# Causal attention on one NeuronCore: the turns of the group outputs by TensorE replaced by a trip through DRAM

## The chip, the core and the metric

The kernel runs on one core of a Trainium2 chip. Five engines of that core work side by side, each on its own instructions in their order: PE (TensorE), DVE (VectorE), ACT (ScalarE), POOL (GpSimd) and SP (SyncE, which here only issues DMAs). They meet through semaphores. The metric is device microseconds of one execution. Three runs of the kernel before gave 1410.13, 1410.52 and 1412.04 us, median 1410.52.

## The reference

Four layers follow each other on x (16 batches of 512 tokens by 128 features): a gated attention, a channel mix, a causal attention of 16 heads and a soft mixture of experts. Each adds its normalized output to x. The change is in the third:

```python
q, k = _apply_rope(split_heads(x @ Wq.T)), _apply_rope(split_heads(x @ Wk.T))
v = split_heads(x @ Wv.T)                                 # 16 heads of 8 features
scores = einsum('bhtd,bhsd->bhts', q, k) * scale          # causal mask: -inf above the diagonal
attn = softmax(scores, axis=-1)
out = einsum('bhts,bhsd->bhtd', attn, v)
return merge_heads(out) @ Wo.T
```

## The kernel before

`causal_attention` works as a software pipeline over batches. In step `s` it takes the exponentials of batch `s`, prepares q and k of `g = s + 2`, finds the row maxima of `m = s + 1` and finishes `p = s - 1`. A step has 20 slots (`SLOTS`); each engine runs its own `step` function, in which every task stands at a written slot `n`, so the order of an engine's instructions is fixed by hand.

In slot `n` PE computes score products of `s` (L1216), products for the maxima of `m` (L1230, masks L1250) and a piece of the product with v (`attend`, L1270). ACT takes two exponentials (L1130), POOL zeroes what lies above the diagonal (`keep_causal`, L1083), DVE reduces the maxima (L944 to L949). PE may only write the next scores when ACT has read those of the slot before, and the next products for maxima when DVE has reduced those of two slots before. These 20 slots make up a step; other tasks stand between them, on the bank of PSUM called `shared`. `SHARED` lists them by slot for PE.

The four heads of a group leave `attend` feature-major: for each head 32 rows, of which 8 are features and row `DH` is the softmax sum (v has a column of ones). Before, ACT copies them to `oT` (`take_group`, L1147), PE turns them token-major (`natural`, L1301, four 128x128 transposes), DVE takes the reciprocals of the sums and scales the heads (`normal_group`, L984 and L988), and when all four groups of a batch are done, PE turns the whole back (`oT`, L1361), ACT copies it to `o_T` (L1174), and PE multiplies with Wo (`out`, L1367, slot 11). ACT copies the result to `y` (L1181), DVE and POOL normalize it to `z`, and POOL adds it to x (L1106).

Beside this runs the preparation of q and k: PE multiplies (`q` in slot 1, `k` in slot 6, L1343), DVE multiplies with cos and sin (L970, L977), SP sends the sin part through a turn of partitions (`turn`, L871), POOL adds (`add_rotated`, L1054, slots 4 and 9) and splits into three bf16 parts with ACT (`take_rest` L1064 and L1069, `take_part` L1139), and SP lays the parts out in DRAM (`lay_out`, L884) and loads them as stacks (`load_stacks`, L893). POOL also takes the reciprocal root for the layer norm of a later batch (`take_rstd`, `take_shift`, slot 11).

`finish_attention` lays the last two steps among the first parts of the mixture (`second`, `third`), since DVE, POOL and PE have free time there.

## Time and profile before

| | |
|---|---|
| median of three runs | 1410.52 us |
| profiled execution | 1408.64 us, span 1406.9 us |
| busy PE, DVE, ACT, POOL | 1286.4, 1114.4, 833.1, 642.9 us |
| attention steps with rotated q and k (0 to 13) | about 410 to 885 us of the span |
| last steps, laid among the mixture's start | about 885 to 992 us |
| DMA | 71.13 MB in the data queue, all issued by SP |

The span is what the trace covers; 1.7 us lie around it. Rows give the start in us from the span's start, then the duration. An engine whose busy time is short of a stretch waited there, and "idle before <- releaser" names what ended the wait. Busy times of PE overlap a little between neighbours, so a piece of PE work is best read from one start to the next.

### The profile page before, as it was taken

The numbers are of one execution on the slowest core, as the hardware profiler recorded it, in microseconds if no ns is written. First come the engines' busy times: TensorE is split into PE (matmuls) and PEld (weight loads), VectorE is DVE, ScalarE is ACT, GpSimd is POOL, SyncE is SP. The second block draws the span as 40 slices with busy tenths as digits, with TensorE's granted clock in tenths as the row PEclk, the third lists the DMA queues.
The fourth block names the chain that finished last, engine by engine and source line by source line (L and its number), as shares of the span: only waits on it lengthen the run. The fifth ranks groups of instructions, "written<-read, shape, count | busy, mean of one in ns | idle before, by whom it ended". The sixth has DMA issues, their size and how long they took to land.

```text
span 1406.9 us, 30109 instructions
## 1 busy us (share of the span) xinstructions
PE 1286.4 (91%) x10596; PEld 781.8 (56%) x10596; DVE 1114.4 (79%) x3149; ACT 833.1 (59%) x1540; POOL 642.9 (46%) x954
## 2 busy tenths in 40 slices
PE   4989899876879999999999999986899999999997
PEld 2666666654544455454444545442566667667675
DVE  5899998765878999999999999863677777777763
ACT  3444444554448888888888888774345444454443
POOL 3444554555635666666666666443222223223211
PEclk9999999999879999999999999998899999999999
DMA  6000000003213333333333333200000000000000
GB/s 201 16 1 1 0 1 1 3 8 98 68 47 107 107 107 107 108 108 107 111 107 110 113 114 105 86 3 1 1 8 9 16 8 16 9 8 16 9 16 15
DMA packets 61303, 73.03 MB, mean 52 GB/s; under 512 B 5540, under 2 KB 50020, under 8 KB 61156
## 3 DMA queue, kind: packets, MB, share of 16 engines
q1 hardware_dynamic: 61156, 71.13, 17.3%
q8 instruction: 85, 1.39, 0.4%
q14 instruction: 62, 0.51, 0.1%
HBM read 32.77 MB, written 29.36 MB: 44 GB/s over the span
## 4 chain that ended last, share of the span: by engine, by line
PE 72%; DVE 11%; issue 5%; POOL 4%; ACT 3%; DMA 3%; SPq 1%; POOLq 0%; DVEq 0%; ACTq 0%
PE ps L1270 9%; PE ps L1216 6%; PE ps L526 5%; PE ps L1762 4%; PE ps L1810 4%; PE ps L1800 4%; PE ps L1698 4%; PE ps L1788 4%; PE ps L1230 3%; DVE att_stacks L266 3%; PE ps L1711 3%; DMA att_prep<-att_prep 3%; PE ps L503 2%; PE ps L1343 2%; PE ps L513 2%
## 5 line engine op out<-in xcount | busy, mean ns | idle before, releaser
L1130 ACT ACTIVATE att_e<-ps 128x512 f32<-128x512 f32 x640 | 349.1, 602 | 63.8 <-PE ps L1216 59.1
L1083 POOL TENSOR_SCALAR_AFFINE_SELECT att_e<-att_e 128x512 f32<-128x512 f32 (+1 forms) x320 | 174.8, 547 | 205.4 <-ACT att_e L1130 196.6
L1216 PE MATMUL ps<-att_stacks 50*128 50x384 bf16 (+3 forms) x1024 | 215.4, 305 | 14.6 <-ACT att_e L1130 10.6
L1230 PE MATMUL ps<-att_stacks 48*128 48x384 bf16 (+3 forms) x1024 | 209.2, 304 | 9.1 <-DVE att_top L947 3.9
L1270 PE MATMUL ps<-att_e,att_v 128*32 128x256 f32 (+2 forms) x2560 | 208.4, 398 | 7.4 <-POOL att_e L1083 5.8
L944 DVE TENSOR_REDUCE att_top<-ps 128x2 f32<-128x1024 f32 x128 | 155.1, 1215 | 25.5 <-PE ps L1250 23.8
L1216 PEld LDWEIGHTS ps<-att_stacks 50*128 50x128 bf16 x1024 | 70.0, 94 | 164.6 <-issue 71.4
L946 DVE TENSOR_REDUCE att_top<-ps 128x2 f32<-128x768 f32 x128 | 121.6, 950 | 13.0 <-PE ps L1250 11.4
L1472 DVE TENSOR_REDUCE moe_top<-ps 128x1 f32<-128x512 f32 x128 | 84.4, 681 | 13.2 <-PE ps L1691 13.0
L1250 PEld LDWEIGHTS ps<-att_future_bf 64*128 64x128 bf16 x1280 | 73.8, 96 | 23.4 <-issue 1.3
L1250 PE MATMUL ps<-att_future_bf 64*128 64x128 bf16 (+1 forms) x1280 | 83.0, 206 | 0.0
L1634 ACT ACTIVATE att_stacks<-ps 128x512 f32<-128x512 f32 x64 | 38.2, 597 | 71.7 <-PE ps L1704 71.7
L949 DVE TENSOR_REDUCE att_top<-ps 128x4 f32<-128x1024 f32 x64 | 77.6, 1213 | 0.4 <-PE ps L1250 0.2
L1230 PEld LDWEIGHTS ps<-att_stacks 48*128 48x128 bf16 x1024 | 68.7, 95 | 13.4 <-DVE att_top L947 4.1
L526 PE MATMUL ps<-att_stacks 128*128 128x512 f32 (+3 forms) x256 | 73.4, 441 | 2.4 <-ACT att_stacks L456 2.4
L1270 PEld LDWEIGHTS ps<-att_e,att_v 128*32 128x32 f32 x2560 | 51.4, 108 | 41.2 <-issue 9.4
L236 POOL TENSOR_TENSOR moe_ln_y_shifted<-moe_ln_y_moments,eps 128x4 f32<-128x4 f32 x16 | 3.2, 200 | 148.3 <-DVE moe_ln_y_moments L228 148.3
L1698 PE MATMUL ps<-att_prep 128*128 128x512 f32 x128 | 67.0, 627 | 0.2
L526 PEld LDWEIGHTS ps<-att_stacks 128*128 128x128 f32 x256 | 44.5, 194 | 35.3 <-issue 26.1
L1762 PE MATMUL ps<-att_prep,att_stacks 128*128 128x129 f32 x512 | 64.1, 278 | 0.0
L1800 PEld LDWEIGHTS ps<-w,att_stacks 128*128 128x128 f32 x512 | 59.7, 192 | 7.7 <-issue 7.7
L1492 DVE TENSOR_SCALAR att_stacks<-ps,moe_top 128x512 f32<-128x512 f32 x64 | 47.9, 749 | 19.1 <-PE ps L1698 18.9
(197 smaller groups left out, 2922.8 us busy)
## 6 DMA issues: line engine op xcount, KB each, us to landing
att_stacks<-att_laid_out SPq DMA_DIRECT2D x128, 192.0 KB
att_laid_out<-att_prep SPq DMA_DIRECT2D x32, 384.0 KB, 2.9
att_prep<-att_prep SPq DMA_DIRECT2D x64, 128.0 KB, 2.4
att_laid_out<-att_prep SPq DMA_DIRECT2D x32, 256.0 KB, 3.0
x<-in_x SPq DMA_DIRECT2D x16, 256.0 KB, 3.0
att_laid_out<-att_prep SPq DMA_DIRECT2D x32, 128.0 KB, 2.9
out<-x SPq DMA_DIRECT2D x16, 256.0 KB, 2.3
att_stacks<-att_top_row SPq DMA_DIRECT2D x64, 8.0 KB
```

Of the source, the lines that this page charges most:

```text
L526: last = nc.tensor.matmul(ps[:, BK_ATTN + j, kt * P:N], value[:, u, kt, j * P:j * P + P], prob[:, bank, at:at + width(kt)], start=i == 0, ...
L944: r = nc.vector.reduce_max(top[:, 3, h:h + 2], banks, AXX)
L946: nc.vector.reduce_max(top[:, 2, h:h + 2], banks[:, :, 0:3 * P], AXX)
L1083: nc.gpsimd.affine_select(blocks, blocks, pattern, ALU.is_ge, 0.0, 0, -1).then_inc(causal_ok, 1)
L1130: nc.scalar.activation(e[:, j, i * N:i * N + N], ps[:, BK_SCORE + i, :], ACT.Exp, scale=DH ** -0.5).then_inc(exp_ok, 1)
L1216: last = nc.tensor.matmul(ps[:, BK_SCORE + i, c:c + N - tile * P], k_stack[rows, u, pair, tile * P:tile * P + P], q_stack[rows, u, pair, t ...
L1230: nc.tensor.matmul(top_bank(n, i)[:, c:c + (qt + 1) * P], q_stack[rows, u, head // 2, qt * P:qt * P + P], k_stack[rows, u, head // 2, 0:(q ...
L1250: last = nc.tensor.matmul(out, future_picks[rows, k, :], keys, start=False, stop=k == 1, skip_group_check=True)
L1270: last = nc.tensor.matmul(ps[32 * h:32 * h + 32, BK_ATTN, start:end], v[:, u, tile, group * GH + h, :], src, start=piece == 0, stop=tile = ...
L1698: nc.tensor.matmul(ps[:, BK_LOGIT + i % 2, :], tokenT[:, u, i * P:i * P + P], slotT[:, :], start=True, stop=False, skip_group_check=True). ...
L1762: last = nc.tensor.matmul(wide(e), weight[:, t, e * P:e * P + P], token[:, u, t, :], start=t == 0 and e == 2 * j, stop=t == T - 1, skip_gr ...
L1800: last = nc.tensor.matmul(ps[:, BK_T + half, e % 2 * D:e % 2 * D + D], hiddenT[:, j, e * P:e * P + P], w2[:, j, :], start=j == 0 and e % 2 ...
```

## The change

PE no longer turns outputs: the four `natural` tasks and `oT` leave `SHARED`, and with them `normal_group` on DVE and the copy to `o_T` on ACT. Instead SP stores every group as it stands (`store_group`, 256 KB, four per batch), and when the fourth is stored it loads the 16 rows of sums as a 128x64 tile and the features straight as `o_T` (`load_heads`). DVE takes all reciprocals of a batch in one instruction (`invert_sums`, slot 7), SP stores them (`store_rsums`) and loads them back, every row eight times, as `scale` (`load_scale`), and POOL multiplies `o_T` with it (`scale_heads`, slot 12). `out` moves from slot 11 to 13, and what follows it moves back by two slots; the addition to x moves to slot 1 of the next step, and a step `B + 1` is added for the last one.

```diff
-SHARED = ((0, "aT", 2), (1, "q", 2), (3, "natural_late", -1), (4, "top_late", 0), (5, "oT", -1), (6, "k", 2),
-          (8, "natural_0", 0), (11, "out", -1), (13, "natural_1", 0), (14, "top_early", 1), (16, "v", 1),
-          (18, "natural_2", 0))
+SHARED = ((0, "aT", 2), (1, "q", 2), (4, "top_late", 0), (6, "k", 2), (13, "out", -1), (15, "top_early", 1),
+          (17, "v", 1))
...
+                def store_group(b, group):
+
+                    sp.wait_ge(oT_ok, GROUPS * b + group + 1)
+                    if group == 0 and b >= 2:
+                        sp.wait_ge(sums_in, 16 * (b - 1))
+                        sp.wait_ge(o_in, 16 * (b - 1))
+                    sp.dma_start(o_laid[b % 2, group * GH:(group + 1) * GH].rearrange("h c n -> (h c) n"),
+                                 oT[:, :]).then_inc(group_out, 16)
+
+                def load_heads(b):
+
+                    sp.wait_ge(group_out, 16 * GROUPS * (b + 1))
+                    upto(sp, rsums_ok, b)
+                    sp.dma_start(sums[:, :], o_laid[b % 2, :, DH, :]).then_inc(sums_in, 16)
+                    upto(sp, out_mm, b)
+                    sp.dma_start(o_T[:, :], o_laid[b % 2, :, 0:DH, :]).then_inc(o_in, 16)
+
+                def store_rsums(b):
+
+                    sp.wait_ge(rsums_ok, b + 1)
+                    upto(sp, scale_in, 16 * b)
+                    sp.dma_start(rsums_laid.rearrange("h (k j) -> (h k) j", k=DH), rsums[:, :]).then_inc(rsums_out, 16)
+
+                def load_scale(b):
+
+                    sp.wait_ge(rsums_out, 16 * (b + 1))
+                    upto(sp, o_T_ok, b)
+                    sp.dma_start(scale[:, :], rsums_laid.unsqueeze(1).broadcast_to([NH, DH, N])).then_inc(scale_in, 16)
...
+                def invert_sums(b):
+
+                    dve.wait_ge(sums_in, 16 * (b + 1))
+                    upto(dve, rsums_out, 16 * b)
+                    nc.vector.reciprocal(rsums[:, :], sums[:, :]).then_inc(rsums_ok, 1)
...
-                        if live(p) and n == 3:
-                            normal_group(p, 3)
-                        for group, slot in enumerate((8, 13, 18)):
-                            if live(s) and n == slot:
-                                normal_group(s, group)
+                        if live(p) and n == 7:
+                            invert_sums(p)
...
-                        if live(p) and n == 12:
+                        if live(p) and n == 14:
                             dve.wait_ge(y_ok, p + 1)
                             take_stats(core, ln_y, lambda t: y[:, t, :])
...
+                def scale_heads(b):
+
+                    pool.wait_ge(o_in, 16 * (b + 1))
+                    pool.wait_ge(scale_in, 16 * (b + 1))
+                    nc.gpsimd.tensor_tensor(o_T[:, :], o_T[:, :], scale[:, :], ALU.mult).then_inc(o_T_ok, 1)
...
+                        if live(p) and n == 12:
+                            scale_heads(p)
...
-                    upto(act, natural_mm, k)
+                    upto(act, group_out, 16 * k)
                     nc.scalar.copy(oT[:, :], ps[:, BK_ATTN, :]).then_inc(oT_ok, 1)
```

On PE, around slot 13 of a middle step (L1270 before and L1312 now are `attend`; L1308 is `top_rows`). Before:

```order
L1270 MATMUL ps<-att_e,att_v 32x256 [waits att_causal_ok,att_oT_ok]
L1270 MATMUL ps<-att_e,att_v 32x256 x3
L1301 MATMUL ps<-ident,att_o_groupT 128x128 [waits att_oT_ok,att_y_ok]
L1301 MATMUL ps<-ident,att_o_groupT 128x128 x3
L1216 MATMUL ps<-att_stacks 128x256 [waits att_exp_ok,att_top_ok]
```

Now, at the same place:

```order
L1312 MATMUL ps<-att_e,att_v 32x256 [waits att_causal_ok,att_oT_ok]
L1312 MATMUL ps<-att_e,att_v 32x256 x3
L1387 MATMUL ps<-Wo_T,att_o_T 128x128 [waits att_o_T_ok,att_rope_ok]
L1387 MATMUL ps<-Wo_T,att_o_T 128x128 x3
L1258 MATMUL ps<-att_stacks 128x256 [waits att_exp_ok,att_top_ok]
```

`out` stands where `natural_1` stood, and waits for `o_T_ok`, which POOL now gives. Nothing else of PE can pass it.

On POOL, slots 10 to 14 of a middle step (L1083 before and L1121 now are `keep_causal`). Before:

```order
L1064 TENSOR_TENSOR att_prep<-att_prep 128x512 [waits att_rest_last_ok,att_part_ok]
L1083 AFFINE_SELECT att_e<-att_e 128x2x128 [waits att_exp_ok]
L236 TENSOR_TENSOR att_ln_x_shifted<-att_ln_x_moments,eps 128x4 [waits att_ln_x_moments_done,att_a_ok]
L240 TENSOR_TENSOR att_ln_x_rstd<-att_ln_x_shifted,minus_half 128x4 [waits att_ln_x_shifted_done]
L247 TENSOR_TENSOR att_ln_x_minus_mean<-att_ln_x_moments,minus_one 128x4
L251 TENSOR_TENSOR att_ln_x_shift<-att_ln_x_minus_mean,att_ln_x_rstd 128x4 [waits att_ln_x_rstd_done,att_ln_x_shifted_done]
L1083 AFFINE_SELECT att_e<-att_e 128x2x256 [waits att_exp_ok] x2
L1069 TENSOR_TENSOR att_prep<-att_prep 128x512 [waits att_k_laid_in,att_rest_ok,att_part_ok]
```

Now:

```order
L1102 TENSOR_TENSOR att_prep<-att_prep 128x512 [waits att_rest_last_ok,att_part_ok]
L1121 AFFINE_SELECT att_e<-att_e 128x2x128 [waits att_exp_ok]
L236 TENSOR_TENSOR att_ln_x_shifted<-att_ln_x_moments,eps 128x4 [waits att_ln_x_moments_done,att_a_ok]
L240 TENSOR_TENSOR att_ln_x_rstd<-att_ln_x_shifted,minus_half 128x4 [waits att_ln_x_shifted_done]
L247 TENSOR_TENSOR att_ln_x_minus_mean<-att_ln_x_moments,minus_one 128x4
L251 TENSOR_TENSOR att_ln_x_shift<-att_ln_x_minus_mean,att_ln_x_rstd 128x4 [waits att_ln_x_rstd_done,att_ln_x_shifted_done]
L1121 AFFINE_SELECT att_e<-att_e 128x2x256 [waits att_exp_ok]
L1127 TENSOR_TENSOR att_o_T<-att_o_T,att_o_scale 128x512 [waits att_scale_in,att_o_in]
L1121 AFFINE_SELECT att_e<-att_e 128x2x256 [waits att_exp_ok]
L1107 TENSOR_TENSOR att_prep<-att_prep 128x512 [waits att_k_laid_in,att_rest_ok,att_part_ok]
```

`scale_heads` (L1127) stands behind the two additions, the layer norm's numbers and the select of slot 12, and ahead of the select of slot 13.

On SP, slots 7 to 10 (L871 before and L873 now are `turn`, L884 and L886 `lay_out`). Before:

```order
L871 DMA att_prep<-att_prep 64x512 [waits att_rope_ok]
L871 DMA att_prep<-att_prep 64x512
L884 DMA att_laid_out<-att_prep 128x3x512 [waits att_part_ok]
L884 DMA att_laid_out<-att_prep 128x2x512 [waits att_part_ok]
L884 DMA att_laid_out<-att_prep 128x512 [waits att_rest_last_ok]
L884 DMA att_laid_out<-att_prep 128x3x512 [waits att_part_ok]
```

Now:

```order
L911 DMA att_sums<-att_o_laid 128x1x64 [waits att_rsums_ok,att_group_out]
L913 DMA att_o_T<-att_o_laid 128x1x512 [waits att_out_mm]
L873 DMA att_prep<-att_prep 64x512 [waits att_rope_ok]
L873 DMA att_prep<-att_prep 64x512
L886 DMA att_laid_out<-att_prep 128x3x512 [waits att_part_ok]
L919 DMA att_rsums_laid<-att_rsums 128x64 [waits att_scale_in,att_rsums_ok]
L904 DMA att_o_laid<-att_o_groupT 128x512 [waits att_o_in,att_sums_in,att_oT_ok]
L886 DMA att_laid_out<-att_prep 128x2x512 [waits att_part_ok]
L886 DMA att_laid_out<-att_prep 128x512 [waits att_rest_last_ok]
L925 DMA att_o_scale<-att_rsums_laid 128x1x512 [waits att_o_T_ok,att_rsums_out]
L886 DMA att_laid_out<-att_prep 128x3x512 [waits att_part_ok]
```

The sums and `o_T` are loaded ahead of the second `turn`, and the reciprocals go out and come back between the `lay_out`s.

## Rows read from the trace of the kernel before

**Rows 1.** Windows of one step: us, then PE, PEld, DVE, ACT, POOL, PEclk, DMA

```profile
594.69:606.01 11.32, 11.03 (x142) 5.44 (x141) 10.50 (x22) 9.50 (x20) 9.34 (x15) 1.00 0.47 147
606.01:629.21 23.20, 23.09 (x284) 11.91 (x281) 22.28 (x43) 19.73 (x40) 12.47 (x20) 1.00 0.31 90
```

**Rows 2.** Timeline of PE, the same step: start, us, instruction

```profile
601.73 1.16 PE L1367 MATMUL ps<-Wo_T,att_o_T 128*128 128x128 f32 x8
...
606.01 0.66 PE L1301 MATMUL ps<-ident,att_o_groupT 128*128 128x128 f32 x4
...
626.55 0.66 PE L1361 MATMUL ps<-ident,att_o 128*128 128x128 f32 x4
627.14 0.39 PE L1216 MATMUL ps<-att_stacks 50*128 50x512 bf16 x1
...
628.15 1.12 PE L1343 MATMUL ps<-att_prep,Wk_T 128*128 128x512 f32 x2
629.21 0.23 PE L1216 MATMUL ps<-att_stacks 50*128 50x128 bf16 x1
```

**Rows 3.** Timeline of POOL, slots 8 to 12 of the same step

```profile
597.89 0.64 POOL L1083 TENSOR_SCALAR_AFFINE_SELECT att_e<-att_e 128x512 f32<-128x512 f32 x1 [0.82 <-ACT att_e L1130]
...
600.54 1.27 POOL L1054 TENSOR_TENSOR att_prep<-att_prep 128x512 f32<-128x512 f32 x1 [0.18 <-issue]
...
602.54 1.16 POOL L1064 TENSOR_TENSOR att_prep<-att_prep 128x512 f32<-128x512 f32 x1 [0.37 <-ACT att_prep L1139]
...
605.74 0.65 POOL L1083 TENSOR_SCALAR_AFFINE_SELECT att_e<-att_e 128x512 f32<-128x512 f32 x1
```

**Rows 4.** Timeline of ACT: exponentials of slots 11 and 12

```profile
602.37 1.08 ACT L1130 ACTIVATE att_e<-ps 128x512 f32<-128x512 f32 x2
...
603.80 1.11 ACT L1130 ACTIVATE att_e<-ps 128x512 f32<-128x512 f32 x2
```

**Rows 5.** Timeline of DVE: sin product of k, a reduction, statistics of y

```profile
596.66 0.68 DVE L977 TENSOR_TENSOR att_prep<-ps,sin 128x512 f32<-128x512 f32 x1
...
602.14 1.21 DVE L944 TENSOR_REDUCE att_top<-ps 128x2 f32<-128x1024 f32 x1
...
605.14 0.86 DVE L212 BATCH_NORM_STATS2 att_ln_y_stats<-att_y 128x6 f32<-128x128 f32 x4
```

**Rows 6.** DVE's normalizing of groups, and a short reciprocal: duration ns min/median/max

```profile
L984 DVE RECIPROCAL att_o_rsum<-ps x64: 224/246/258, 423.2 to 971.5; 128x16 f32<-128x16 f32 x64
L988 DVE TENSOR_TENSOR att_o<-ps,att_o_rsum x64: 290/291/293, 423.5 to 971.8; 128x128 f32<-128x128 f32 x64
...
L1519 DVE RECIPROCAL moe_slot_rsum<-ps x32: 150/169/171, 1002.6 to 1385.1; 128x2 f32<-128x2 f32 x32
```

**Rows 7.** DMAs of `lay_out`: issue ns min/median/max, then time to landing

```profile
L884 SPq DMA_DIRECT2D att_laid_out<-att_prep x96: 332/488/1702, 317.2 to 887.2; - x96
...
DMA to landing us min/median/max: 1.7/2.9/4.5
```

**Rows 8.** Timeline of PE in the last steps: a wait for POOL

```profile
935.68 1.08 PE L1270 MATMUL ps<-att_e,att_v 128*32 128x256 f32 x8 [2.03 <-POOL att_e L1083]
```

**Rows 9.** Windows behind waits of PE, columns as in rows 1

```profile
880.70:884.00 3.30, 1.96 (x24) 0.83 (x26) 1.11 (x1) 3.27 (x7) 1.92 (x4) 1.00 0.47 155
884.00:887.50 3.50, 3.50 (x31) 1.95 (x27) 2.57 (x8) 2.16 (x5) 2.36 (x3) 0.51 0.55 179
...
935.30:942.00 6.70, 6.32 (x40) 2.39 (x41) 3.81 (x14) 2.75 (x5) 2.57 (x5) 0.50 0.00 1
```

**Rows 10.** Timeline of the attention's end, all engines

```profile
970.06 0.59 ACT L1147 COPY att_o_groupT<-ps 128x512 f32<-128x512 f32 x1 [1.61 <-PE ps L1270]
...
973.16 0.66 PE L1729 MATMUL ps<-ident,att_prep 128*128 128x128 f32 x4 [0.34 <-DVE att_prep L1581]
...
981.74 1.91 PE L1367 MATMUL ps<-Wo_T,att_o_T 128*128 128x128 f32 x8
...
988.43 0.84 DVE L212 BATCH_NORM_STATS2 att_ln_y_stats<-att_y 128x6 f32<-128x128 f32 x4
```

More of the change, by code:

```diff
@@ L788, in causal_attention @@
         e = L.sb("e", [P, 5, 2 * N])
-        oT = L.sb("o_groupT", [P, N])
-        o_rsum = L.sb("o_rsum", [P, T, GH])
-        o, o_T = L.sb("o", [P, T, NH, DH]), L.sb("o_T", [P, N])
+        oT, o_T = L.sb("o_groupT", [P, N]), L.sb("o_T", [P, N])
+        sums, rsums = L.sb("sums", [P, NH * N // P]), L.sb("rsums", [P, NH * N // P])
+        scale = L.sb("o_scale", [P, N])
+        o_laid = nc.dram_tensor("att_o_laid", [2, GROUPS * GH, 32, N], F32).ap()
+        rsums_laid = nc.dram_tensor("att_rsums_laid", [NH, N], F32).ap()
         y, z = L.sb("y", [P, T, D]), L.sb("z", [P, T, D])
@@ L900, in step @@
                     if live(s):
                         load_top_row(s, 1, u)
+                    if live(p):
+                        load_heads(p)
                     if live(g):
                         turn(g, 1)
+                        lay_out(g, 0, 0, u)
+                    if live(p):
+                        store_rsums(p)
+                    if live(s):
+                        store_group(s, 0)
                     if live(g):
-                        for part in range(PARTS):
+                        for part in range(1, PARTS):
@@ L906, in step @@
                             lay_out(g, 0, part, u)
+                    if live(p):
+                        load_scale(p)
+                    if live(g):
                         lay_out(g, 1, 0, u)
@@ L1089, in step @@
                             keep_causal(s, n)
+                        if live(done) and n == 1:
+                            pool.wait_ge(z_ok, 2 * done + 2)
+                            pool.sem_inc(core.tick, 1)
+                            nc.gpsimd.tensor_tensor(x[:, done, :, :], x[:, done, :, :], z[:, :, :],
+                                                    ALU.add).then_inc(x_ok, 1)
+                        if live(p) and n == 12:
+                            scale_heads(p)
                         if live(g):
@@ L1170, in step @@
                             take_top_rows(s, 1)
-                        if live(p) and n == 5:
-                            act.wait_ge(o_T_mm, p + 1)
-                            upto(act, out_mm, p)
-                            nc.scalar.copy(o_T[:, :], shared).then_inc(o_T_ok, 1)
                         for group, slot in enumerate((7, 12, 17)):
@@ L1177, in step @@
                                 take_group(s, group)
-                        if live(p) and n == 11:
+                        if live(p) and n == 13:
                             act.wait_ge(out_mm, p + 1)
@@ L1288, in use_shared @@
                         pe.wait_ge(v_ok, b + 1)
-                    elif name == "oT":
-                        pe.wait_ge(o_T_ok, b + 1)
-                    elif name == "out":
+                    else:
                         pe.wait_ge(y_ok, b + 1)
-                    else:
-                        group = 3 if name == "natural_late" else int(name[-1])
-                        pe.wait_ge(o_ok, GROUPS * b + group + 1)
-                def natural(b, group):
-                    pe.wait_ge(oT_ok, GROUPS * b + group + 1)
-                    for t in range(T):
-                        last = nc.tensor.transpose(shared_td[:, t, :], oT[:, t * P:t * P + P], core.ident[:, :])
-                    last.then_inc(natural_mm, 1)
                 def top_rows(b, half):
@@ L1353, in step @@
                                 top_rows(m, 0)
-                            elif task == "natural_late":
-                                natural(p, 3)
-                            elif task.startswith("natural"):
-                                natural(s, int(task[-1]))
-                            elif task == "oT":
-                                pe.wait_ge(o_ok, GROUPS * p + GROUPS)
-                                for t in range(T):
-                                    last = nc.tensor.transpose(shared_td[:, t, :], o[:, t, :, :].rearrange(
-                                        "p h d -> p (h d)"), core.ident[:, :])
-                                last.then_inc(o_T_mm, 1)
                             elif task == "out":
@@ L1848, in finish_attention @@
     step(B, 0, range(6, 20))
+    step(B + 1, 1, range(0, 2))
     remainder()
```

52 lines of the change are left out of this document (22 added, 30 removed).

## The prediction, made before the changed kernel ran

> **What bounds the kernel now.** The page's busy line, in the table above, only says that PE and DVE are the busy engines; the 40 slices show attention as the stretch in which both are nearly full. So the next view is the windows of one step, cut at two points that the argument needs: the end of `k` on PE (slot 6) and the end of PE's slot 13. In the second window the reader is to see PE busy 23.09 of 23.20 us and DVE 22.28; in the first 11.03 and 10.50 of 11.32 [rows 1]. A step takes 34.52 us, from one end of `k`, the cut at 594.69, to the next, where after its 1.06 us the score product follows at 629.21 [rows 2]. PE is the bound, DVE is 1.7 us per step behind it, so PE work that goes is worth its time only until DVE, or something that PE waits for, is late.
>
> The third view is POOL's timeline between those cuts, because the change puts a task there for which PE waits. With t = 0 at the end of `k`: the select of slot 8 starts at 597.89 (t = 3.20), the addition for `k` at 600.54 (5.85), the select of slot 12 ends at 605.74 + 0.65 = 606.39 (11.70), and in between POOL waits only 0.18 and 0.37 us [rows 3]. PE ends slot 13 at 606.01 (11.32), ahead of POOL [rows 2]. POOL has nothing to do for 12.7 us of the step [rows 1], and yet here it is full.
>
> **The change part by part.**
>
> PE loses five blocks of four transposes per step. One takes 0.59 us from its start to the next instruction (626.55 to 627.14) [rows 2]; five are 2.95. If PE were the only bound, 14 steps would give 41 us.
>
> POOL gets `scale_heads` behind the select of slot 12. The nearest row is the addition of the same shape, 1.27 us [rows 3]. POOL's chain cannot start earlier: the select of slot 8 waits for exponentials whose scores PE writes after `k`, and the addition for the sin product of DVE, which ends at 596.66 + 0.68 (t = 2.65) [rows 5], and its DMA; the split then waits for ACT's cast of the sum. None of this contains a turn. So `out` cannot start before 11.70 + 1.27 + some 0.1 for the signal: t = 13.05.
>
> When would PE be there? ACT takes the exponentials of slot 11 only after that cast, from 602.37 to 603.45, and those of slot 12 end at 604.91; without the copy of `y` between them, 0.46 us earlier, at 604.45 (t = 9.8) [rows 4]. PE needs them for slot 13, which ended 1.10 us behind them (606.01) and would now end at 605.55 (t = 10.9). So PE stands for about 2.2 us in front of `out`, with all later scores, and DVE and ACT behind them, waiting too. Slot 14 starts at 13.05 + 1.1 = 14.15 (the 1.16 of `out` in the row overlaps its successor a little); before, it started at 11.32 + 0.59 = 11.91. The first part of a step gets 2.24 us longer.
>
> The second part, from slot 14 to the end of the next `k`, loses four of the five blocks: 23.20 - 0.59 is 22.61 before, 22.61 - 3 x 0.59 = 20.84 after, and PE has 0.11 us of idle there at most to give back [rows 1]. That is 1.77 us shorter. The step comes to 14.15 + 20.84 = 34.99 us, 0.47 longer, with PE at full speed; 0.36 is the floor.
>
> DVE may add to that. In the second part it loses three of the four normalizings, 3 x (0.246 + 0.291) = 1.6 [rows 6]; one reduction, 1.21, moves ahead of the stall, and the statistics of y, 0.86, move into it from slot 12 to 14 [rows 5]: 22.28 - 1.6 - 1.2 + 0.86 = 20.3. It can begin when PE has written the products of slot 14, some 0.8 us into it (an estimate, half of a slot of 34.52 / 20), so it ends 0.3 late, and a late sin product delays the next addition. I take 0.25 of a range from 0 to 0.5: a step of 35.2, 0.7 longer. The new reciprocal of 128x64 is between the 0.246 of 16 elements [rows 6] and four times that; on the slope from 2 elements (0.169) to 16 it is 0.51. DVE has time for it while PE stands, so it costs nothing; without the stall it would count in full.
>
> Then the clock. After a wait of 2.03 us [rows 8] the granted clock is 0.50, the lower of its two levels (1.2 of 2.4 GHz), for 6.7 us; in another stretch, in which PE was busy 1.96 of 3.30 us, 0.51 follows for 3.5 us [rows 9]. A stall of 2.2 us in every step resembles these. At half clock PE does in 3.4 us what takes 1.7, and it is the bound right behind the stall; the 0.25 that DVE was late is absorbed. A step with one such stretch is 2.2 us longer (0.47 + 1.7), with 6.7 us 3.8. Before such a stretch PE was idle elsewhere too, here it is full otherwise, so I take it for two steps of three: 2.2 x 2/3 + 0.7 / 3 = 1.7 per step.
>
> The Trainium skill, "TensorE: Matmul & The Clock Gate" (Part 1: The HAM clock gate), says that the slow rate is the default and that activity releases it, which speaks against trading PE work for a wait. By that rule taken for every stall, the cost would be 2.2 in all 13 steps and the time 6 us above mine; the two stretches above agree with it, and no row here shows a stall amid full slots.
>
> The transfers. SP issues eight more DMAs per step beside 22, about 0.49 us each [rows 7]: 15 of 34.5 us. After the sin product (t = 2.65) come two `turn`s, one `lay_out` and the store of the reciprocals, issued by 4.8; it lands 2.9 later by the median of `lay_out`, `load_scale` follows and lands by 11.1, ahead of the 11.70 at which POOL asks. With the shortest landing, 1.7, it is 8.7; with the longest, 4.5, 14.3, which is 2.6 late [rows 7]. I take the median and no cost. Behind `load_scale` SP holds the `lay_out`s of k and the stacks of the next step, which have 12 slots. DVE's wait for the sums holds all reductions behind it, but the fourth group is copied in slot 2 and asked for in slot 7, five slots or 8.6 us later, and a store and a load take 5.8. A group's buffer also has five slots until it is needed again. 1.6 MB more per step is 47 GB/s on top of 147 at a DMA share of 0.47 [rows 1]. ACT loses a copy of 0.59, as the one in [rows 10]; it is hidden, since ACT is not the bound.
>
> The ends. Step 0 has no `p`, so no stall, and is some 2 us shorter; step 14 has no q and k, so POOL is freer, 1.3 shorter (2.95 less a wait of 1.2 for the select and the scaling, and its DVE bound); step 15 some 1. At the very end the group's last copy starts at 970.06 and the mixture's first transposes wait until 973.16 behind the turns [rows 10]: these start 3.0 us earlier. But `invert_sums` now stands on DVE where the statistics of y stood, at 988.43 [rows 10], thus at 985.4, and only then follow the reciprocal 0.5, issue 0.4, store 2.9, issue 0.5, load 2.9, scaling 1.27, `out` 1.91 at the low clock [rows 10] and the copy 0.6: statistics at 996.4, not 988.43. Nothing of the mixture on DVE can pass it, so 8 us; with landings of 1.7 and 4.5 it is 5.6 to 11.2. For the part of it in which the mixture's PE work catches up I take 7.
>
> Sum: 13 stalled steps (1 to 13) x 1.7 = 22.1; ends -2 - 1.3 - 1 + 7 = +2.7; together 24.8. On the profiled execution's 1408.64 that is 1433.4. This execution was 1.9 below the median of the runs, so the median comes to 1435.
>
> **The rivals.**
>
> B: the stall without the clock. If the granted clock stays at 1.00, 13 steps x 0.36 to 0.97 is 5 to 13 and with the ends 7 to 15: 1417 to 1426, say 1421. For it speaks that PE is full right before and after; against it [rows 8, 9].
>
> C: the scale comes late. If the two hops through DRAM take 4.5 us each, POOL asks 2.6 us before it is there; decided from 11.70 on. Each step is then 2.6 longer on top: 34 more, 1469, or 1452 if it happens in half of the steps. Against it: the median row is 0.6 us early. For it: the stores add to a window with a share of 0.47.
>
> D, the other side: POOL reaches `scale_heads` before PE reaches `out`. It decides where POOL's chain ends 2.2 us earlier in relation to PE, by t = 10.9, for instance because PE is slowed in slots 7 to 13 by DVE. Then DVE is the bound: 32.78 busy [rows 1] less 4 x 0.537 plus 0.51 is 31.1, with its present 1.7 of waits 32.9; 32 in the middle, 2.5 less than now, 13 x 2.5 = 33, with the ends 30: 1380. Against it speaks that all that precedes `scale_heads` on POOL hangs on the end of `k`, not on the turns.
>
> E: a wash, where stall and saving cancel and early steps pay for the end: 1408 to 1413.
>
> **How the numbers follow.** Main forecast 0.50, B 0.20, C 0.10, D 0.11, E 0.09. About 0.2% (2.8 us) is what a measurement of this kernel can tell from no change. Slower: the main forecast, B and C, 0.80; no change E, 0.09; faster D, 0.11. The range leaves out D and the worst of C: 1408 to 1458. The main case alone spans 1428 (low clock in one step of three) to 1443 (6.7 us of it in half of the steps).
>
> **What would show it.** PE idle in front of the multiplication with Wo in slot 13, released by POOL's multiplication, 1.5 to 3 us in 13 steps; POOL with no idle from the addition for `k` to that multiplication; steps of 35 to 38 us; granted clock under 1.00 in the attention's windows; statistics of the last y near 996 plus the shift of the steps. The forecast is wrong if the multiplication with Wo never waits, if steps are under 34.5 us, or if the wait is ended by a DMA rather than by POOL.

## The result, and the profile after

The changed kernel takes 1456.26 us (median of 4 runs, 1451.02 to 1460.28) against 1410.33 of the kernel before beside it: ratio 1.034, 95% interval 1.031 to 1.037. It is slower, as forecast, but by 46 us where 25 were forecast. The profiled execution is 1452.57 us, span 1450.7, so 43.9 above the one of before. (In what follows the medians of before beside the runs are 1406 to 1410 us; ratios are to these.)

Where the 43.9 us are, by the ends of `k` on PE: that of step 0 comes 4.7 us earlier and the period behind it is 1.2 shorter (-5.9); the twelve regular periods take 38.10 us each, not 34.77 (+40.0); from the last `k` to the end of the span it is 544.2, not 534.5 (+9.7). Windows of one step after, cut at two ends of `k` and at the start of `out`, columns as in [rows 1]:

```profile
715.21:728.35 13.14, 9.93 (x129) 4.21 (x129) 11.15 (x19) 9.85 (x20) 10.92 (x17) 0.88 0.71 213
728.35:753.26 24.91, 23.80 (x273) 12.31 (x273) 19.93 (x40) 19.37 (x38) 11.93 (x19) 0.92 0.36 105
```

In the first part PE idles 3.2 us, in the second 1.1; before it was 0.29 and 0.11 [rows 1]. The granted clock is below 1.00 in both. PE in this step: two gaps, one for ACT's exponentials at slot 12 and one for the scaling, then `out` at half clock (2.05 us, before 1.16 [rows 2]):

```profile
721.60 0.42 PE L1312 MATMUL ps<-att_e,att_v 128*32 128x128 f32 x8
723.71 0.21 PE L1258 MATMUL ps<-att_stacks 50*128 50x128 bf16 x1 [1.69 <-ACT att_e L1176]
...
728.35 2.05 PE L1387 MATMUL ps<-Wo_T,att_o_T 128*128 128x128 f32 x8 [1.30 <-POOL att_o_T L1127]
```

POOL in the same step, against [rows 3]. From the addition for `k` to the scaling it never rests longer than 0.37 us, and four instructions (1.7 us, to 726.33) prepare the layer norm of a later batch ahead of the scaling:

```profile
721.14 1.27 POOL L1092 TENSOR_TENSOR att_prep<-att_prep 128x512 f32<-128x512 f32 x1 [0.39 <-issue]
722.37 0.41 POOL L1121 TENSOR_SCALAR_AFFINE_SELECT att_e<-att_e 128x256 f32<-128x256 f32 x1
723.15 1.15 POOL L1102 TENSOR_TENSOR att_prep<-att_prep 128x512 f32<-128x512 f32 x1 [0.37 <-ACT att_prep L1185]
724.25 0.40 POOL L1121 TENSOR_SCALAR_AFFINE_SELECT att_e<-att_e 128x256 f32<-128x256 f32 x1
724.63 0.20 POOL L236 TENSOR_TENSOR att_ln_x_shifted<-att_ln_x_moments,eps 128x4 f32<-128x4 f32 x1
724.91 1.03 POOL L240 TENSOR_TENSOR att_ln_x_rstd<-att_ln_x_shifted,minus_half 128x4 f32<-128x4 f32 x1
...
726.33 0.64 POOL L1121 TENSOR_SCALAR_AFFINE_SELECT att_e<-att_e 128x512 f32<-128x512 f32 x1
726.94 1.26 POOL L1127 TENSOR_TENSOR att_o_T<-att_o_T,att_o_scale 128x512 f32<-128x512 f32 x1
```

Who ended the idle time in front of the scaling, and who waited for it, over all 16 batches (13.1 of the 28.9 us and 3.7 of the 3.9 us belong to the last batch):

```profile
  DMA att_o_scale<-att_rsums_laid: 3.9, 2
  ACT att_e L1176: 0.8, 1
who waited for it (us, times):
  PE ps L1387: 28.9, 15
```

The end, DVE: the reciprocal of the last batch stands behind the mixture's statistics, and the row statistics of the last y come 126.63 us after the last `k` (906.58); before, 115.94 (988.43 [rows 10] less 872.49):

```profile
1023.76 0.28 DVE L228 BATCH_NORM_AGGREGATE moe_ln_x_moments<-moe_ln_x_stats 128x2 f32<-128x6 f32 x3
1023.96 0.52 DVE L1031 RECIPROCAL att_rsums<-att_sums 128x64 f32<-128x64 f32 x1
1033.21 0.88 DVE L212 BATCH_NORM_STATS2 att_ln_y_stats<-att_y 128x6 f32<-128x128 f32 x4 [8.73 <-ACT att_y L1223]
```

### The profile page after: what moved, and what is told of

It reads as the page before. It is cut to its first block, busy times and chain, and to the rows that moved or that the text cites. A ratio compares the mean times of both kernels' runs of the same rounds, so it can differ in the third digit from the quotient of the medians.

```text
span 1450.7 us, 29466 instructions
## 1 busy us (share of the span) xinstructions
PE 1269.7 (88%) x10276; PEld 759.4 (52%) x10276; DVE 1090.7 (75%) x3037; ACT 831.9 (57%) x1524; POOL 660.1 (46%) x970
## 3 DMA queue, kind: packets, MB, share of 16 engines
q1 hardware_dynamic: 79588, 97.36, 22.1%
## 4 chain that ended last, share of the span: by engine, by line
PE 55%; DVE 23%; issue 7%; POOL 7%; DMA 4%; ACT 3%; SPq 1%; POOLq 0%; DVEq 0%; ACTq 0%
PE ps L526 5%; PE ps L1782 4%; PE ps L1718 4%; PE ps L1830 4%; PE ps L1820 4%; PE ps L1808 4%; DVE att_top L994 4%; PE ps L1312 3%; DVE att_top L992 3%; PE ps L1258 3%; DVE att_stacks L266 3%; PE ps L1731 3%; PE ps L503 2%; DMA att_prep<-att_prep 2%; PE ps L513 2%
## 5 line engine op out<-in xcount | busy, mean ns | idle before, releaser
L1121 POOL TENSOR_SCALAR_AFFINE_SELECT att_e<-att_e 128x512 f32<-128x512 f32 (+1 forms) x320 | 173.5, 545 | 214.4 <-ACT att_e L1176 212.9
L1258 PE MATMUL ps<-att_stacks 50*128 50x512 bf16 (+3 forms) x1024 | 228.8, 319 | 48.1 <-ACT att_e L1176 29.7
L1272 PE MATMUL ps<-att_stacks 48*128 48x384 bf16 (+3 forms) x1024 | 222.1, 317 | 8.6 <-DVE att_top L995 3.4
L1312 PE MATMUL ps<-att_e,att_v 128*32 128x256 f32 (+2 forms) x2560 | 219.6, 418 | 8.2 <-POOL att_e L1121 6.6
L1292 PEld LDWEIGHTS ps<-att_future_bf 64*128 64x128 bf16 x1280 | 77.8, 100 | 25.0 <-issue 4.5
L1292 PE MATMUL ps<-att_future_bf 64*128 64x128 bf16 (+1 forms) x1280 | 86.4, 213 | 0.0
L1312 PEld LDWEIGHTS ps<-att_e,att_v 128*32 128x32 f32 x2560 | 52.5, 111 | 43.7 <-issue 12.5
L1808 PE MATMUL ps<-att_stacks,w 128*128 128x512 f32 x128 | 61.3, 602 | 0.5 <-ACT att_stacks L1684 0.5
```

The lines of the kernel that those rows point to most:

```text
L1121: nc.gpsimd.affine_select(blocks, blocks, pattern, ALU.is_ge, 0.0, 0, -1).then_inc(causal_ok, 1)
L1258: last = nc.tensor.matmul(ps[:, BK_SCORE + i, c:c + N - tile * P], k_stack[rows, u, pair, tile * P:tile * P + P], q_stack[rows, u, pair, t ...
L1272: nc.tensor.matmul(top_bank(n, i)[:, c:c + (qt + 1) * P], q_stack[rows, u, head // 2, qt * P:qt * P + P], k_stack[rows, u, head // 2, 0:(q ...
L1292: last = nc.tensor.matmul(out, future_picks[rows, k, :], keys, start=False, stop=k == 1, skip_group_check=True)
L1312: last = nc.tensor.matmul(ps[32 * h:32 * h + 32, BK_ATTN, start:end], v[:, u, tile, group * GH + h, :], src, start=piece == 0, stop=tile = ...
L1808: nc.tensor.matmul(ps[:, BK_LOGIT + j % 2, :], w1[:, j * P:j * P + P], slot_inT[:, :], start=True, stop=True).then_inc(hidden_mm, 1)
```

## The experiments

"Step" is the mean of the 12 regular periods from `k` to `k` in the profiled execution. The expectations speak of six theories: (1) the wait at `out` and the half clock around it; (2) the trips through DRAM slow the step; (3) ACT and DVE are held up, in their order, behind `out`; (4) `k`'s own chain leaves a second gap at slot 12; (5) a slot lasts as long as its fullest engine, so the slots are the unit; (6) POOL's queue between slots 9 and 13 holds up `out`.

| run | edit to the changed kernel | us | ratio, 95% interval | step us |
|---|---|---|---|---|
| (before) | | 1410.3 | | 34.77 |
| (after) | none | 1456.3 | 1.034 (1.031 to 1.037) | 38.10 |
| e1_warm | useless matmuls ahead of `out` | 1459.1 | 1.035 (1.031 to 1.038) | 38.21 |
| e2_nowait | `out` does not wait for POOL | 1424.1 | 1.009 (1.006 to 1.013) | 36.38 |
| e3_notrips | no DRAM trips | 1444.2 | 1.025 (1.022 to 1.027) | 38.12 |
| e4_late | `out` at slot 15 | 1434.2 | 1.017 (1.014 to 1.020) | 36.54 |
| e5_pad | useless transposes at slots 8, 11 | 1452.2 | 1.032 (1.028 to 1.036) | 38.02 |
| e6_k5 | `k` at slot 5 | 1447.9 | 1.028 (1.024 to 1.032) | 38.13 |
| e7_late_cast | e4, k's additions and casts later | 1420.1 | 1.009 (1.006 to 1.012) | 35.63 |
| e8_late_k5 | e4 and e6 | 1424.2 | 1.012 (1.008 to 1.016) | 36.09 |
| e9_v9 | `v` at slot 9 | 1444.7 | 1.027 (1.024 to 1.030) | 37.38 |
| e10_spread | e4, e9, layer-norm numbers at POOL's slot 9, ACT's normalizations at 11 and 16 | 1431.5 | 1.018 (1.016 to 1.020) | 35.96 |
| e11_spread_tail | e10 and e12 | 1432.0 | 1.017 (1.014 to 1.021) | 36.12 |
| e12_tail | last reciprocal ahead of the maxima | 1456.3 | 1.036 (1.033 to 1.039) | 38.10 |
| e13_num | layer-norm numbers behind the scaling, ACT's first normalizations at 16 | 1429.3 | 1.015 (1.013 to 1.018) | 36.33 |
| e14_num_v9 | e13 and e9 | 1432.0 | 1.018 (1.015 to 1.022) | 36.52 |
| e15_spread2 | e10 with the numbers at 14, both normalizations at 16 | 1410.3 | 1.001 (0.999 to 1.003) | 34.77 |
| e16_hook | last reciprocal between two maxima | 1447.3 | 1.028 (1.026 to 1.031) | 37.85 |
| e17_spread2_hook | e15 and e16 | 1403.1 | 0.995 (0.994 to 0.997) | 34.80 |

**The transfers (e3).** Every store and load of the change is left out; POOL multiplies constant tiles.

```diff
-                    pool.wait_ge(o_in, 16 * (b + 1))
-                    pool.wait_ge(scale_in, 16 * (b + 1))
+                    pool.wait_ge(rsums_ok, b + 1)
+                    upto(pool, out_mm, b)
...
```

> All DRAM trips of the change are gone (no stores of group outputs, no loads of heads, sums and scale); GpSimd multiplies constant tiles at the same place and the output waits for it, so attention's own result is left out of the output. Theory 1: the wait for GpSimd remains (scale at 11.7 us after k, behind its layer-norm numbers): k to k 37-38 us, 1435-1455 us. Theory 2: the step falls to about the time before, 1400-1415.

The step stays at 38.12: the 1.6 MB more per batch cost nothing there, as the prediction took it. From the last `k` to the end it is 535.1 us, against 544.2 with the trips and 534.5 before: they cost 9 us in the last batch. This run also has a step without any half clock, windows as above:

```profile
526.65:540.08 13.43, 9.29 (x130) 4.04 (x129) 11.41 (x19) 9.82 (x19) 10.88 (x17) 1.00 0.46 143
540.08:563.57 23.49, 22.34 (x272) 11.10 (x273) 19.93 (x40) 19.25 (x38) 12.09 (x19) 1.00 0.28 79
```

So at full clock a step takes 36.92 us; e16, which leaves these steps as they are, has one too, of 36.94. Less 1.1 for `out`, the second part is 22.39 long: the forecast had 20.84. Two steps of the changed kernel itself, of 37.31 and 37.19 us, have their half clock ahead of `out` alone, and from `out` to the next `k` they take 23.5 us as here.

**The clock (e1, e5, e8).** e1 fills the wait with two products like `q`; e5 puts transposes of the identity at slots 8 and 11.

```diff
                             elif task == "out":
+                                for _ in range(2):
+                                    nc.tensor.matmul(shared, w_q[:, :], aT[:, u, :], start=True, stop=True)
```

> The changed kernel with two 128x512 q-like matmuls into the free shared bank just before the output matmul's wait; their result is overwritten. They fill about 2.1 us of the 2.2 us for which TensorE waits for GpSimd there, so the stall stays and only TensorE's idleness in it goes. Theory 1 (the stall costs about 0.5 us a step net, the half clock around it 3.0): the granted clock in the steps rises to 1.0, k to k falls from 38.1 to 35.0-35.5 us, 1415-1425 us in all. Theory 2 (the DRAM trips slow the second part of the step): no change, 1450-1458. Theory 3 (ScalarE and VectorE held up in order behind the output, not the clock): 1450-1460 with the clock back at 1.0.

```diff
+                        if live(g) and n in (8, 11):
+                            pe.wait_ge(rope_ok, 4 * g + 4)
+                            for t in range(T * (1 if n == 8 else 2)):
+                                nc.tensor.transpose(shared_td[:, t % T, :], core.ident[:, :], core.ident[:, :])
```

> The changed kernel with useless transposes of the identity into the free shared bank where before.py had work between k and slot 12: four at slot 8 (0.6 us) and eight at slot 11 (1.2 us); their result is overwritten. Theory 4 (what the second gap comes from: k's own chain - rotation, DMA turn, GpSimd's addition, ScalarE's cast at slot 10 - ends a fixed 7.2 us after k, and the removed tensor work at slots 8 and 11 had covered ScalarE's wait for it): the wait of the scores at slot 12 for ScalarE goes from about 1.7 us to under 0.4, the output is reached at 12.6-13 us as its heads come, the clock stays at full, k to k 35-35.8, 1412-1428 us, although 1.8 us of work is added a step. Theory 1 (only the wait at the output counts) and theory 2 (the trips): 1450-1480, no gain from added work.

Neither did what the theory that it was made for said (e5's 1452 lies where theories 1 and 2 had it). In e1 the half clock still comes in each step (54 us of it in 13 steps; in the changed kernel 78), the gap at slot 12 is left, and the fill ends late: `out` starts 14.2 to 17.1 us after `k`. So e1 does not price the clock. In e5 the scores' wait for ACT falls from 18.3 to 8.6 us in ten steps, but the wait at `out` grows from 10.8 to 17.0: POOL comes to the scaling as before (12.07 us after `k` on the mean of twelve steps; in the changed kernel 12.01), and PE, with less of the wait at slot 12 and of the half clock, is at `out` 0.7 us earlier (11.59; 12.27). e8 has no half clock in these steps at all. Windows of ten steps, of before, after and e8, one fence each:

```profile
520.00:880.00 360.00, 353.21 (x4354) 179.50 (x4347) 338.99 (x658) 302.11 (x599) 225.52 (x340) 1.00 0.37 107
```

```profile
520.00:880.00 360.00, 317.77 (x3804) 152.46 (x3798) 298.89 (x543) 278.39 (x543) 218.98 (x326) 0.93 0.47 144
```

```profile
520.00:880.00 360.00, 318.58 (x4000) 150.58 (x3998) 310.67 (x568) 288.64 (x570) 226.38 (x340) 1.00 0.50 150
```

With the clock at 1.00 and no wait at `out`, e8's step is 36.09, still 1.3 above before, and PE is idle 41 of 360 us, DVE 49: neither is full. The clock is a part, and not the one that is missing here.

**The wait at `out` (e2, e6, e13).** e2 lets POOL scale into a tile that nobody reads; e6 moves `k`; e13 moves the layer-norm numbers on POOL.

```diff
-                                pe.wait_ge(o_T_ok, p + 1)
+                                pe.wait_ge(o_in, 16 * (p + 1))
...
```

> The output matmul waits only for the loaded heads; GpSimd scales at the same place, but into a tile that nobody reads, so the division by the softmax sums is left out of the result. All DMAs, instructions and their order stay. Theory 1: no stall at the output, full clock, k to k 33-34.8 us, 1385-1412 us. Theory 2: 1440-1455, since every transfer is still there. Theory 3: like theory 1, since the output comes in time, but by the waits of ScalarE and VectorE alone: the clock may stay low.

```diff
-SHARED = (... (4, "top_late", 0), (6, "k", 2), ...
+SHARED = (... (3, "top_late", 0), (5, "k", 2), ...
...
```

> The changed kernel with k's matmul at slot 5 in place of 6 and the late top rows at slot 3 in place of 4 (slot 5 and slot 3 were left empty by the change), VectorE's and ScalarE's parts of the two with them; nothing is left out. All that hangs on k, the cast at slot 10 and GpSimd's scaling at slot 12, then starts about 1.7 us earlier against TensorE's slots. Theory 4: both gaps shrink under 0.6 us, full clock in most steps, k to k 32.5-34.5, 1375-1412 us. Theory 1: 1395-1420. Theory 2: 1440-1456, unchanged.

```diff
-                        if live(l) and n == 11:
+                        if live(l) and n == 14:
                             upto(pool, a_ok, T * l)
                             take_rstd(core, pool, ln_x, l)
...
```

> The changed kernel with GpSimd's layer-norm numbers at slot 14 in place of 11, behind the scaling of the heads, and ScalarE's first two normalizations at 16 in place of 15; nothing is left out. Theory 6 (GpSimd's queue between slots 9 and 13, 7.4 us long against TensorE's 5.6, gates the output): 1.9 us of it gone, the output stands at 12.0-12.6 us after k in place of 13.1, bounded by the landing of the scale at about 11.1, TensorE's wait there falls from about 1.6 to under 0.8, k to k 35.5-37, 1415-1441 us. If k's chain or the DRAM trips gate it: 13.0-13.1 us after k as before, 1450-1457 us.

Without the wait 32 us go (e2; 1424 us, where 1412 at most was expected: something else is left). e6 missed the ranges of theories 4 and 1 (its 1448 is in that of theory 2, which e3 rules out), and is the more telling: with `k` a slot earlier, `out` mostly comes 14.2 us after `k` instead of 13.1, so hardly earlier against the slots. POOL in e6 shows why: the addition for `k` now has its data, and starts right behind the select of slot 9, which had to wait for POOL's own work:

```profile
718.07 0.64 POOL L1121 TENSOR_SCALAR_AFFINE_SELECT att_e<-att_e 128x512 f32<-128x512 f32 x1 [0.79 <-ACT att_e L1176]
718.67 1.16 POOL L1107 TENSOR_TENSOR att_prep<-att_prep 128x512 bf16<-128x512 f32 x1
719.78 0.63 POOL L1121 TENSOR_SCALAR_AFFINE_SELECT att_e<-att_e 128x512 f32<-128x512 f32 x1
720.39 1.27 POOL L1092 TENSOR_TENSOR att_prep<-att_prep 128x512 f32<-128x512 f32 x1
```

e13 gives 27 us, and both its time and its step are in the ranges expected. With the numbers out of the way `out` starts 12.3 to 13.7 us after `k`, and five times in these ten steps POOL now waits for the scale to land. One of them:

```profile
598.32 0.64 POOL L1121 TENSOR_SCALAR_AFFINE_SELECT att_e<-att_e 128x512 f32<-128x512 f32 x1 [0.76 <-ACT att_e L1176]
599.34 1.26 POOL L1127 TENSOR_TENSOR att_o_T<-att_o_T,att_o_scale 128x512 f32<-128x512 f32 x1 [0.39 <-DMA att_o_scale<-att_rsums_laid]
```

**The slots (e4, e7 to e10, e14, e15).** The stretch of slot n is taken here from the last mask product of its unit on PE to that of the next, so that it holds the slot's task. Means of nine steps, in us, the sum over all 20 slots:

| slot | before | after | e9 | e13 | e17 |
|---|---|---|---|---|---|
| 3, 5, 18, 19 | 7.31 | 5.80 | 5.81 | 5.80 | 6.18 |
| 9 | 1.35 | 1.46 | 2.34 | 1.46 | 2.26 |
| 11 | 2.68 | 3.14 | 2.28 | 3.11 | 2.26 |
| 13 | 1.91 | 4.84 | 4.87 | 4.27 | 1.62 |
| 15 | 1.50 | 1.69 | 1.87 | 1.70 | 2.57 |
| 16 | 2.11 | 2.25 | 2.25 | 1.48 | 1.52 |
| 17 | 1.51 | 2.32 | 1.23 | 2.32 | 1.73 |
| all 20 | 34.83 | 38.05 | 37.79 | 36.65 | 34.79 |

```diff
-SHARED = (... (6, "k", 2), (13, "out", -1), (15, "top_early", 1), ...
+SHARED = (... (6, "k", 2), (13, "top_early", 1), (15, "out", -1), ...
...
```

> The output matmul goes from slot 13 to 15 (the early top rows take 13), its copy, the row statistics, the normalization and the addition to x each two slots later; nothing is left out. TensorE comes to the output at about 14.4 us after k, the scaled heads are there at 12.95. Theory 1: no stall, full clock, k to k about 33-34.8 us, 1385-1415 us. Theory 2: 1440-1455. Theory 3: 1420-1440, since the order of the copy and the statistics costs as before, only later.

```diff
-                            for w, slots_of in enumerate(((4, 6, 8), (9, 10, 13))):
+                            for w, slots_of in enumerate(((4, 6, 8), (10, 11, 14))):
...
```

> The run with the output at slot 15, and with GpSimd's addition of k at slot 10 (was 9), its rests at 11 and 14 (10 and 13), ScalarE's casts of k at 11 and 14 (10 and 13); nothing is left out. Theory 4: ScalarE no longer waits 2 us at slot 10, so the scores at slot 12 or 13 wait under 1 us, k to k 33-35 us against 36.4, 1385-1415 us. Theory 1 and 2: as the run with the output at slot 15, 1430-1438.

> Output at slot 15 and k at slot 5 together; nothing is left out. Theory 4: no gap of TensorE by ScalarE or GpSimd is left between slots 8 and 16, VectorE (31.4 us of work a step) and TensorE (31.2 at full clock) bound the step at 32-33.5 us, 1370-1395 us, faster than both kernels. Theory 2: 1430 or more.

```diff
-SHARED = (... (15, "top_early", 1), (17, "v", 1))
+SHARED = (... (6, "k", 2), (9, "v", 1), ...
...
```

> The changed kernel with v's matmul and its copy at slot 9 in place of 17; nothing is left out. Theory 5 (slots are the unit: the engines go through them in step, a slot lasts as long as its fullest engine, so tensor work taken out of a slot saves time only where TensorE filled it; the change put v at slot 17 beside ScalarE's copy of the group, and left slot 12 to ScalarE's wait for k's chain): slots 16 and 17 fall from 4.57 to about 3.4 us, slot 9 grows by about 0.9, slot 11's wait for ScalarE falls by about 0.8; k to k 36.8-37.3 against 38.1, 1432-1442 us. If only the clock and the wait at the output counted: 1450-1455.

e4, e7 and e8 end the wait at `out`, and none comes back to before. e7 and e8 miss every range; e4's 1434 is in that of theory 3, but e15 below keeps the same order behind `out` and has no such cost. The blocks that left slots 18, 3 and 5 are worth 1.3 us and 0.18 more at 19, but slots 16 and 17 are 0.95 longer. Slots 16 and 17 of one step, before and after:

```profile
714.53:716.63 2.10, 2.10 (x32) 1.65 (x36) 2.06 (x5) 1.78 (x5) 1.60 (x4) 1.00 0.02 4
716.63:718.15 1.52, 1.48 (x25) 0.60 (x25) 1.48 (x3) 1.52 (x4) 0.40 (x1) 1.00 0.18 24
```

```profile
734.71:736.96 2.25, 1.25 (x24) 0.62 (x28) 1.65 (x7) 2.11 (x5) 0.40 (x1) 1.00 0.16 47
736.96:739.28 2.32, 2.32 (x33) 1.66 (x36) 1.29 (x2) 1.85 (x5) 1.13 (x4) 1.00 0.13 44
```

After, PE has 1.25 us of work in slot 16 and waits there; in slot 17 it has `v`, and DVE waits. ACT, then PE, in that slot 16:

```profile
734.09 0.57 ACT L1199 COPY att_top_row<-ps 16x512 bf16<-16x512 bf16 x1 [0.18 <-PE ps L1338]
734.57 0.87 ACT L258 ACTIVATE att_prep<-x,att_ln_x_shift,att_ln_x_rstd 128x128 f32<-128x128 f32 x2
735.35 2.27 ACT L1176 ACTIVATE att_e<-ps 128x512 f32<-128x512 f32 x4
```

```profile
736.07 0.21 PE L1258 MATMUL ps<-att_stacks 50*128 50x128 bf16 x1 [1.00 <-DVE att_top L995]
```

The profile names DVE, but the kernel lets these scores wait only for the reduction of slot 15, over at 734.88, and for ACT's first exponential of slot 16, the first of the four, over at 735.92. In each of the twelve regular steps PE goes on some 0.14 us behind that exponential; in three of them the reduction that is named ends later still. So it is ACT, with its copy of the top rows and two normalizations, that is last in slot 16. Before, `v` lay in slot 16, covered that wait, and PE came for these scores only at 715.90. The change had moved `v` from 16 to 17 and the copy of the top rows on ACT from 14 to 15, beside the two normalizations. e9 moves `v` alone, and slots 16 and 17 fall from 4.57 to 3.48, as expected (3.4), all of it in slot 17; slot 9 gains 0.88, slot 11 loses 0.86. The total was expected at 1432 to 1442 and came to 1444.7: `out` waits as before. In e13 the normalizations went from 15 to 16 with the numbers, and slot 16 falls from 2.25 to 1.48.

```diff
-SHARED = (... (6, "k", 2), (13, "out", -1), (15, "top_early", 1), (17, "v", 1))
+SHARED = (... (6, "k", 2), (9, "v", 1), (13, "top_early", 1), (15, "out", -1))
...
```

> As the run with the output at slot 15, and v at slot 9, GpSimd's layer-norm numbers at slot 9 ahead of k's addition (was 11), the aggregate before them at 8, ScalarE's normalizations at 11, 16, 18, 19 (was 15, 15, 18, 19), its copy of the early top rows at 14; nothing is left out. Theory 5: no slot with more than one extra on ScalarE or TensorE; k to k 33.8-35.2 us, full clock in most steps, 1402-1420 us. If the imbalance of slots is not what counts: as the run with the output at slot 15, 1430-1438.

> As the run before, and v's matmul and copy at slot 9 in place of 17. Theories 5 and 6 add: slots 16 and 17 about 1.1 us shorter, slot 12's wait for ScalarE covered, no wait at the output: k to k 34.3-35.5, 1402-1422 us. If the two effects share one cause: no better than the run before.

> The output at slot 15, v at slot 9, GpSimd's numbers at slot 14, ScalarE's normalizations at 16, 16, 18, 19 and its copy of the early top rows at 14; nothing is left out. Theories 5 and 6: no engine waits over 1 us in slots 8 to 18, full clock in nearly all steps, k to k 33-34.5 us, 1392-1410 us, no slower than the kernel before. If a cost is left that neither theory names: 1420 or more.

e10 has the edit above and missed; its 1432 is what its rival said, no better than e4. With the numbers ahead of it, the addition for `k` begins 7.6 us after `k` (changed kernel 6.2), and slot 11 takes 3.36 us. e14 missed too, and is no better than e13, as its rival said: against e13, slots 11 and 17 lose 0.55 and 0.60 us, but slots 9 and 7 gain 0.80 and 0.31, and slot 13 keeps its wait (4.42, e13 4.27), since `v` now stands between `k` and `out`; why slot 7 grows was not tried. Of these runs only the one with all three, `out` at 15, `v` at 9 and the numbers at 14 (e15), comes back to a step of 34.77, that of before. That is just outside what was expected (at most 34.5 us a step and 1410 in all). Why five blocks less on PE make this step no shorter than that of before, no run shows.

**The last batch (e11, e12, e16, e17).**

```diff
-    step(B, 0, range(0, 6))
+    step(B, 0, range(0, 8))
     third()
...
```

> The changed kernel with only that order of the last batch (slots 6 and 7 ahead of the first maxima); nothing is left out. The output of the last batch falls from 1030.5 to about 1024-1025 us: 1446-1451 us in all, 5-7 less than the changed kernel. If the last batch's chain is hidden by the mixture layer: 1453-1456.

> As the run before, and in the last batch the step's slots 6 and 7 (VectorE's reciprocal of the sums among them) stand ahead of the first maxima of the mixture layer in place of behind them; nothing is left out. The scale of the last batch should land about 6 us earlier: 5-7 us less than the run before.

Both missed, with no gain at all: DVE then stands 5.16 us for the sums, with the mixture's maxima behind it (e12).

```profile
1012.94 0.55 DVE L1031 RECIPROCAL att_rsums<-att_sums 128x64 f32<-128x64 f32 x1 [5.16 <-DMA att_sums<-att_o_laid]
```

e16 puts it between two of these maxima, by when the sums are there:

```diff
                 top_unit(f, fu, 4)
                 top_unit(f, fu, 5)
+            if isinstance(s, int) and s == -1:
+                early()
...
```

> The changed kernel with the last batch's reciprocal of the sums put into VectorE's program of the mixture layer, behind its sixth maximum, where the sums have landed some 3 us before, in place of behind the mixture's statistics; nothing is left out. It then stands near 1016.6 in place of 1023.96, with everything behind it: 6-7.5 us less, 1447-1451 us. If the last batch's chain is hidden or bounded elsewhere: 1453-1457.

```profile
1013.22 1.49 DVE L1492 TENSOR_REDUCE moe_top<-ps 128x1 f32<-128x512 f32 x2 [1.21 <-PE ps L1713]
1014.63 0.54 DVE L1031 RECIPROCAL att_rsums<-att_sums 128x64 f32<-128x64 f32 x1
...
1027.77 0.87 DVE L212 BATCH_NORM_STATS2 att_ln_y_stats<-att_y 128x6 f32<-128x128 f32 x4 [5.44 <-ACT att_y L1223]
```

> The version with the output at slot 15, v at slot 9, GpSimd's numbers at 14 and ScalarE's normalizations spread, and the last batch's reciprocal behind the mixture's sixth maximum; nothing is left out. 6-7.5 us less than without the last edit: 1400-1406 us, 0.1 to 0.5% faster than the kernel before, and 3.5% faster than the changed kernel.

Both medians are as expected. The traces show less of it: from the last `k` to the end e16 takes 540.6 us (544.2 without the edit), and the rest of its gain lies in steps that the edit does not touch; the reciprocal comes 7.2 us earlier after the last `k`, the statistics 3.3, since POOL now has the mixture's own numbers ahead of the scaling. e17 keeps the whole change and is faster than either kernel: 0.5% below before, 3.7% below the changed kernel (1403.1 against 1456.3).

## Why the prediction was right and wrong

- **The mechanism held.** `out` waits for POOL in 15 of 16 batches, behind a POOL that rests 0.37 us at most, and comes 13.0 to 14.3 us after `k` in the twelve regular steps (mean 13.42; forecast 13.05). In the steps without half clock (e3, e16) PE stands there for 1.9 us; the forecast had 2.2. Over the thirteen steps of the changed kernel it is 0.4 to 1.9, mean 1.15, since a PE at half clock comes later into the same wait. The scale is there when POOL asks in all but two batches (0.2 us late in one, 3.7 in the last); rivals B, C and E did not come.
- **Its reason held too.** The prediction hung POOL's chain on the end of `k`. In each of the twelve steps the addition for `k` starts 0.13 us after the second transfer of `k`'s turn has landed, and in eleven of them the scaling 5.8 us after the addition. That landing comes 5.7 to 7.0 us after `k`, mean 6.06. In the step that the prediction read it came at 5.72; this is the 0.37 between 13.05 and 13.42. The trips are not its cause: without them (e3) it comes at 6.15. POOL's own queue is nearly as tight a bound: in e6 the addition waits for POOL itself in ten of twelve steps.
- **Rival D** said that a PE that comes to `out` behind POOL leaves DVE as the bound, with 1380 us. In e4, e7 and e8 PE never waits there, and the steps are 35.6 to 36.5 us, not 32; in e8 DVE is idle for 49 of 360 us.
- **The step that failed:** "The second part ... loses four of the five blocks: ... 20.84 after". At full clock it is 22.39 (e3), 0.22 shorter than the 22.61 of before, not 1.77. 1.5 us did come at the slots that lost blocks, but slots 15 to 17 gave 1.1 of it back, as the table shows. The prediction priced the blocks that left, and nothing for the tasks that moved, `v` and the top rows. Where `v` had been, in slot 16, ACT is last (2.11 of 2.25 us), so PE only waits there; where it came, in slot 17, PE is full (2.32). Over 13 steps these 1.55 us are 20, and the 0.37 at `out` are 5; the mean step of before is 0.25 above the one that the prediction read, which takes 3 back. The steps came out 21 above the forecast (13 x 3.33 against 22.1).
- **The clock term was about right in size, by luck, and wrong in its form.** 38.10 less 36.92 is 1.2 us per step; the forecast had 1.0 (1.7 with, 0.7 without). But the half clock comes in every step, for 6 us on average, not in two of three for 3.4, and costs a fifth of its length. Ahead of `out`, where PE would wait for POOL anyway, it cost nothing in the two steps of 37.31 and 37.19 us; why it costs so little elsewhere was not tried. The Trainium skill, "TensorE: Matmul & The Clock Gate" (Part 1: The HAM clock gate), has activity release the slow rate; that every step of the changed kernel falls back agrees with it, but the 1.7 us put on each such step were too many: 1.2.
- **DVE's 0.25** is not seen: DVE is idle for 7.0 of the 38.05 us of the step shown, and the wait of 1.00 us for which the profile names it is ACT's.
- **The ends** were +2.7 and are about +0.5 in the same terms: the start is 5.9 shorter, where 2 were forecast (no run shows why; in e1, e12 and e16, which leave it alone, it is 4.9 to 5.0), and the tail 9.7 longer, where its terms (7, -1.3, -1 and one stalled step) made 6.4. The reciprocal on DVE was the right place: the statistics come 10.7 later, the forecast 8, and moving it (e16) takes 9 us off the median, of which the tail of the trace shows 3.6.

## What to carry to other kernels

Where several engines go through slots in step, an instruction taken off one engine pays only in slots where that engine is the last; compare the slots' stretches one by one, moved tasks included, and not the sum over a part. A task on which another engine waits wants its lead counted in the whole chain between the two, here PE's scores, ACT's exponentials, POOL's queue: one slot was too little, three were enough. Here a trip of long latency cost nothing in the middle of the pipeline, where POOL's queue was later than it, and 9 us in the last batch; its first step there should be put where its data has just landed.

## What the runs showed of the hardware

A small DVE instruction can last as long as a POOL instruction beside it. In e10 the split of the maxima (128x32), 0.19 us in its median, took 1.17 to 1.30 in twelve of 32 cases, and each of the twelve ended 0.05 us after POOL's addition for `k`; the other twenty took 0.28 at most. One of the twelve, DVE first, then POOL:

```profile
708.17 1.18 DVE L1009 SCALAR_TENSOR_TENSOR att_top_parts<-att_top,att_top_parts 128x32 bf16<-128x32 f32 x1
```

```profile
708.04 1.26 POOL L1092 TENSOR_TENSOR att_prep<-att_prep 128x512 f32<-128x512 f32 x1
```

The Trainium skill, "SBUF — State Buffer" (SBUF: two separate sides), says that a DVE instruction with two inputs in SBUF and a POOL instruction that reads SBUF lock a shared pair of ports against each other for a whole instruction. The two ends, 709.35 and 709.30, agree with it, and so do the other eleven; no run here took the POOL instruction away to show it.
